# Exp of two expert gates as a power of e on GpSimd, with activation tables loaded early and one pass for two norms

## The diff under test

In the GELU and SwiGLU gates, Exp moves from ScalarE to GpSimd, as e raised to the logits. A one-column activation of Gelu or Silu at the head of the stage makes ScalarE load that table there. In GpSimd's program the power stands behind the third weight split of a GELU stage. The SwiGLU stage takes both norms from one pass of statistics, with one power of twice the width; its second transpose moves between the two halves of the first expert's products, and VectorE's product of the first hidden part moves behind the start of the softmax. The step that puts the core's own tokens first writes x in place, without the copy.

```diff
+        self.base = sb("base", [P, TB * NE])
+        self.warm = sb("warm", [P, 1])
...
+    def take_table(self, act, function):
+
+        act.activation(self.warm[:, :], self.mhalf[:, 0:1], function)
+
+    def exp(self, pool, n, ready, done):
+
+        pool.wait_ge(ready, 1)
+        pool.tensor_tensor(self.gates[1][:, 0:n], self.base[:, 0:n], self.gates[0][:, 0:n], ALU.pow).then_inc(done, 1)
...
+class NormPair:
...
+    def dve_first(self, eng, ch):
+        m, nt = self.m, self.tiles
+        for t in range(nt):
+            last = eng.bn_stats(m.stats[:, t, :], self.src[:, t, :])
+        ch.link(last)
+        for t in range(nt):
+            last = eng.bn_aggr(m.mv[:, t, :], m.stats[:, t, :])
+        ch.link(last)
+        eng.tensor_scalar(m.var[:, nt:2 * nt], m.mv[:, 0:nt, 1], 1 + LN_EPS, LN_EPS * LN_EPS, ALU.mult, ALU.add)
+        eng.tensor_scalar(m.var[:, 0:nt], m.mv[:, 0:nt, 1], 1.0, LN_EPS, ALU.mult, ALU.add).then_inc(m.ln_var, 1)
+
+        eng.wait_ge(m.ln_rstd, self.n + 1)
+        self.scale(eng, self.dst, 0)
+        eng.wait_ge(m.ln_norm, self.first + nt // HALF)
+
+    def dve_other(self, eng):
+        self.scale(eng, self.dst2, self.tiles)
+        eng.wait_ge(self.m.ln_norm, self.first + 2 * (self.tiles // HALF))
+
+    def scale(self, eng, dst, at):
+        m = self.m
+        for t in range(self.tiles):
+            last = eng.tensor_scalar(dst[:, t, :], self.src[:, t, :], m.mv[:, t, 0:1], m.rstd[:, at + t:at + t + 1],
+                                     ALU.subtract, ALU.mult)
+            if t % HALF == HALF - 1:
+                last.then_inc(m.ln_norm, 1)
+
+    def pool(self, eng):
+        m, n = self.m, 2 * self.tiles
+        eng.wait_ge(m.ln_var, self.n + 1)
+        eng.tensor_tensor(m.rstd[:, 0:n], m.var[:, 0:n], m.mhalf[:, 0:n], ALU.pow).then_inc(m.ln_rstd, 1)
...
# GeluMoe
     def pool(self, eng):
         self.norm.pool(eng)
-        for e, i in self.order():
+        for e, i in self.order()[:3]:
+            self.low(eng, e, i)
+        self.m.exp(eng, TB * NE, self.s.exp_in, self.s.exp)
+        for e, i in self.order()[3:]:
             self.low(eng, e, i)
...
     def act(self, eng):
         m, s = self.m, self.s
+        m.take_table(eng, ACT.Gelu)
         self.turn.act(eng)
         self.high(eng, 0, 0)
         self.high(eng, 1, 0)
         self.high(eng, 0, 1)
-        eng.wait_ge(s.exp_in, 1)
-        eng.activation(m.gates[1][:, 0:TB * NE], m.gates[0][:, 0:TB * NE], ACT.Exp).then_inc(s.exp, 1)
...
# SwigluMoe
     def pool(self, eng):
         self.norm.pool(eng)
-        self.norm2.pool(eng)
+        self.m.exp(eng, self.tiles * NE, self.s.exp_in, self.s.exp)
...
     def dve(self, eng, ch):
         m, s, nt = self.m, self.s, self.tiles
-        self.norm.dve(eng, ch)
+        self.norm.dve_first(eng, ch)
         self.split_weights(eng, 0)
         self.turn.wait(eng)
         eng.tensor_tensor(self.xl, m.xt[:, 0:self.n], self.xh.bitcast(F32), ALU.subtract).then_inc(s.x_split, 1)
-        self.norm2.dve(eng, ch)
+        self.norm.dve_other(eng)
         self.split_weights(eng, 1)
...
-        hidden(0)
-
...
         softmax_in(eng, ch, m, z3, nt, s.exp_in)
+        hidden(0)
         eng.wait_ge(s.exp, 1)
...
             for half, bank in ((0, 0), (1, 2)):
+                if e == 0 and half == 1:
+                    self.turn2.pe(eng)
...
         up(0)
-        self.turn2.pe(eng)
...
+        m.take_table(eng, ACT.Silu)
         self.turn.act(eng)
+        self.turn2.act(eng)
         silus(0)
-        self.turn2.act(eng)
-        eng.wait_ge(s.exp_in, 1)
-        z = slice(0, self.tiles * NE)
-        eng.activation(m.gates[1][:, z], m.gates[0][:, z], ACT.Exp).then_inc(s.exp, 1)
...
# OwnFirst
-        eng.scalar_tensor_tensor(out=front, in0=b, scalar=second, in1=front, op0=ALU.mult, op1=ALU.add)
-        ch.link(eng.scalar_tensor_tensor(out=back, in0=b, scalar=first, in1=back, op0=ALU.mult, op1=ALU.add))
-        ch.link(eng.tensor_copy(m.x[:, :, :], m.xn[:, :, :]))
+        ch.link(eng.scalar_tensor_tensor(out=a, in0=b, scalar=second, in1=front, op0=ALU.mult, op1=ALU.add))
+        ch.link(eng.scalar_tensor_tensor(out=b, in0=b, scalar=first, in1=back, op0=ALU.mult, op1=ALU.add))
```

More of the change, by code:

```diff
@@ L108, in __init__ @@
         self.mv = sb("mv", [P, TB, 2])
-        self.var = sb("var", [P, TB])
-        self.rstd = sb("rstd", [P, TB])
-        self.mhalf = sb("mhalf", [P, TB])
+        self.var = sb("var", [P, 2 * TB])
+        self.rstd = sb("rstd", [P, 2 * TB])
+        self.mhalf = sb("mhalf", [P, 2 * TB])
+        self.base = sb("base", [P, TB * NE])
+        self.warm = sb("warm", [P, 1])
         self.small = sb("small", [P, 64])
@@ L216, in pool, with __init__ @@
         eng.tensor_tensor(m.rstd[:, 0:nt], m.var[:, 0:nt], m.mhalf[:, 0:nt], ALU.pow).then_inc(m.ln_rstd, 1)
+class NormPair:
+    def __init__(self, m, src, dst, dst2, tiles):
+        self.m, self.src, self.dst, self.dst2, self.tiles = m, src, dst, dst2, tiles
+        self.n, self.first = m.n_ln, m.n_norm
+        halves = tiles // HALF
+        self.other = namedtuple("Other", "first tiles dst")(self.first + halves, tiles, dst2)
+        m.n_ln += 1
+        m.n_norm += 2 * halves
+    def dve_first(self, eng, ch):
[25 more added lines that the diff above has]
+        eng.tensor_tensor(m.rstd[:, 0:n], m.var[:, 0:n], m.mhalf[:, 0:n], ALU.pow).then_inc(m.ln_rstd, 1)
 class Turn:
@@ L288, in pool @@
         eng.memset(self.m.idle[:, :].bitcast(F32), 0.0)
+        eng.memset(self.m.base[:, :], float(np.e))
         eng.memset(self.m.mhalf[:, :], -0.5).then_inc(self.m.ready, 1)
@@ L633, in __init__ @@
         self.xh, self.xl = xh[:, 0:self.n], xl[:, 0:self.n]
-        self.norm = Norm(m, m.x, m.xn, tiles)
+        self.norm = NormPair(m, m.x, m.xn, m.xn2, tiles)
         self.turn = Turn(m, self.norm, [(m.xt[:, :], None, None), (xh, None, None)])
-        self.norm2 = Norm(m, m.x, m.xn2, tiles, twice=True)
-        self.turn2 = Turn(m, self.norm2, [(self.xa, "l3_s", "l3_b")])
+        self.turn2 = Turn(m, self.norm.other, [(self.xa, "l3_s", "l3_b")])
     def sync(self, eng):
```

## What the kernel has to compute

```python
def _L1_ffn_ref(x, w1, b1, w2, b2, w3, b3, gate_w, gate_b):          # NE = 8, TOP_K = 2
    gate_weights = jax.nn.softmax(x @ gate_w + gate_b, axis=-1)
    topk_vals, topk_idx = jax.lax.top_k(gate_weights, TOP_K)
    h = jax.nn.gelu(jnp.einsum('bse,neh->bsnh', x, w1) + b1, approximate=False)
    h = jax.nn.gelu(jnp.einsum('bsnh,nhk->bsnk', h, w2) + b2, approximate=False)
    expert_out = jnp.einsum('bsnh,nhe->bsne', h, w3) + b3
    gathered = jnp.take_along_axis(expert_out, topk_idx[..., None], axis=2)
    return jnp.sum(topk_vals[..., None] * gathered, axis=2)

def _L3_ffn_ref(x, ln_scale, ln_bias, gate_w, Wg, Wu, Wd, sWg, sWu, sWd):   # 8 experts, TOP_K = 2
    xn = (xf - mu) * jax.lax.rsqrt(var + LN_EPS) * ln_scale + ln_bias
    probs = jax.nn.softmax(xn @ gate_w.T, axis=-1)
    tk_probs, tk_idx = jax.lax.top_k(probs, TOP_K)
    tk_probs = tk_probs / (jnp.sum(tk_probs, axis=-1, keepdims=True) + EPS)
    w = jnp.sum(tk_probs[..., None] * onehot.astype(tk_probs.dtype), axis=1)
    out = _swiglu(xf, sWg, sWu, sWd)                # silu(x @ wg) * (x @ wu) @ wd
    for e in range(NUM_EXPERTS):
        out = out + w[:, e:e + 1] * _swiglu(xf, Wg[e], Wu[e], Wd[e])

x = x + 0.5 * _L1_ffn_ref(_layernorm(x), ...)       # around the attention of layer 1, twice
x = x + 0.5 * _L3_ffn_ref(_layernorm(x), ...)       # around the attention of layer 3, twice
```

## Baseline

| what | value |
|---|---|
| median of 3 runs | 917.11 us (917.03 to 917.85) |
| profiled execution, its own time | 922.33 us |
| span of its slowest core | 920.4 us (cores: 898.9 to 920.4) |
| PE busy | 804.0 us (87%) |
| DVE busy | 559.8 us (61%) |
| ACT busy | 436.6 us (47%) |
| POOL busy | 241.4 us (26%) |
| one table load of ScalarE | 1.28 us |
| copy of the own tokens (L2372), once | 0.43 us |
| the two GELU stages' Exp (L588) start at | 214.4 and 409.4 us |
| the two SwiGLU stages' Exp (L791) start at | 770.7 and 891.8 us |

### Profiler output for the unedited kernel

One profiled execution on the slowest core, in us unless ns is written; L12 is line 12 of the kernel. 1 busy time (PEld: TensorE's weight loads), 2 busy tenths in 40 slices (PEclk: granted clock), 3 DMA queues, 4 the chain that ended last, 5 costly groups with the idle time before them and its releaser, 6 DMA issues. The chain is left out here.

```text
span 920.4 us, 13836 instructions; the slowest of 8 cores (898.9 to 920.4 us)
## 1 busy us (share of the span) xinstructions
PE 804.0 (87%) x4613; PEld 573.0 (62%) x4613; DVE 559.8 (61%) x1425; ACT 436.6 (47%) x1022; POOL 241.4 (26%) x290
## 2 busy tenths in 40 slices
PE   4879899876989999969988998888788988987978
PEld 2436566555873366658865774478656756864757
DVE  4456667744446766625456884554568857755954
ACT  2357777416730166637647652200376603216942
POOL 1000000003215444543239740031396500000000
PEclk9665878997998999988999999688799998997999
DMA  4487999413113100031050301000512102200001
GB/s 139 133 233 240 258 325 322 136 27 114 47 57 114 48 2 2 1 140 46 1 179 19 87 18 41 0 1 2 132 57 78 34 1 88 70 4 0 2 26 35
DMA packets 32104, 75.05 MB, mean 82 GB/s; under 512 B 5009, under 2 KB 16289, under 8 KB 29730
## 3 DMA queue, kind: packets, MB, share of 16 engines
q1 hardware_dynamic: 32034, 74.16, 26.3%
HBM read 53.05 MB, written 21.10 MB: 81 GB/s over the span
## 5 line engine op out<-in xcount | busy, mean ns | idle before, releaser
L75 PE MATMUL bank<-parts 128*128 128x512 f32 (+1 forms) x346 | 144.0, 416 | 28.7 <-ACT arena L599 8.8
L76 PE MATMUL bank<-parts 128*128 128x512 f32 (+1 forms) x346 | 136.4, 394 | 0.0
L79 PE MATMUL bank<-parts 128*128 128x512 f32 (+1 forms) x346 | 136.0, 393 | 0.0
L1255 ACT ACTIVATE arena<-arena,small 128x512 f32<-128x512 f32 (+3 forms) x160 | 104.5, 654 | 65.6 <-DVE small L1242 65.3
L216 POOL TENSOR_TENSOR rstd<-var,mhalf 128x4 f32<-128x4 f32 (+1 forms) x15 | 14.5, 968 | 397.1 <-DVE var L202 397.1
L1242 DVE CUSTOM_DVE_ANT_0 arena<-bank,arena 128x512 f32<-128x512 f32 (+3 forms) x128 | 74.4, 583 | 52.7 <-PE bank L1229 45.5
L75 PEld LDWEIGHTS bank<-parts 128*128 128x128 f32 x346 | 67.6, 195 | 55.6 <-issue 23.6
L1287 PE MATMUL bank<-mats,arena 128*128 128x128 f32 x544 | 96.5, 312 | 1.5 <-ACT arena L1255 0.6
L1287 PEld LDWEIGHTS bank<-mats,arena 128*128 128x128 f32 x544 | 65.5, 155 | 38.2 <-issue 26.3
L79 PEld LDWEIGHTS bank<-parts 128*128 128x128 f32 x346 | 68.2, 197 | 14.3 <-DVE parts L681 0.5
L1301 DVE COPY arena<-bank 128x512 f32<-128x512 f32 (+2 forms) x112 | 70.3, 628 | 10.4 <-PE bank L1287 10.3
(11 more groups left out here) (316 smaller groups left out, 1500.2 us busy)
## 6 DMA issues: line engine op xcount, KB each, us to landing
shift<-arena SPq DMA_DIRECT2D x16, 1280.0 KB, 9.4
arena<-shift SPq DMA_DIRECT2D x16, 1024.0 KB, 10.1
arena<-in_l_w SPq DMA_DIRECT2D x68, 192.0 KB, 4.6
arena<-in_l_w SPq DMA_DIRECT2D x16, 514.0 KB, 6.2
arena<-in_l_w SPq DMA_DIRECT2D x9, 384.0 KB, 3.3
arena<-in_l_qk SPq DMA_DIRECT2D x8, 258.0 KB, 2.6
stacks<-in_stacks SPq DMA_DIRECT2D x1, 1280.0 KB
arena<-in_l_w SPq DMA_DIRECT2D x9, 128.0 KB, 2.0
```

The source lines that it names most:

```text
L75: pe.matmul(out, wh, xh, start=start, stop=False)
L76: pe.matmul(out, wl, xh, start=False, stop=False)
L79: return pe.matmul(out, wh, xl, start=False, stop=stop)
L1255: eng.activation(sc, sc, ACT.Exp, scale=-1.0, bias=self.at(self.stats, i), accum_out=self.sum_of(i)).then_inc(s.exp, 1)
```

## On the chip

Change in run time: +1.6%.

| | before | changed |
|---|---|---|
| median, first timing | 917.48 us (917.03 to 920.40) | 931.48 us (929.16 to 937.94); with a fourth run of 974.91 us, 934.71 us |
| changed / before, first timing | | 1.0161, 95% interval 1.0094 to 1.0228 |
| changed / before, second timing | | 1.0146, 95% interval 1.0034 to 1.0259 |
| profiled execution: span of the slowest core | 920.4 us | 929.6 us (cores 913.2 to 929.6) |
| PE / DVE / ACT / POOL busy | 804.0 / 559.8 / 436.6 / 241.4 us | 810.4 / 561.3 / 431.6 / 260.1 us |

Some executions have the cores of one die at a lower clock; they are left out of every ratio and mean here. The kernel became slower, by about 1.5%. On the chip of the first four experiments the kernel before took 924.6 us (median) and not 917.5 us, so those runs are told by their ratio to it.

What follows compares the result with a forecast made beforehand. The expert stages' serial chain, not TensorE's work, was taken as the bound. GELU -1.4, first SwiGLU +4.8 and second +1.3 us summed to +4.7 us, with a few tenths back from a table load: 921.5 us, range 916 to 926.

Steps and rivals of the forecast that it cites:

- the term for the two GELU stages: GELU stages: TensorE resumes about 4.3 us earlier, then stalls twice; 0.7 us gain kept per stage, -1.4 us together.
- The price of the power: GpSimd's pow: about 0.38 us plus 0.157 us per column, so 5.4 us for 32 columns and 2.9 us for 16.
- The early Gelu: First GELU stage: Exp and a table load leave the path ahead of Gelu; TensorE resumes about 4.3 us earlier.
- The first SwiGLU stage, +4.8 us: First SwiGLU stage: gate's input about 0.3 us earlier, Exp ends 5.2 us later, first down product waits: +4.8 us.
- the forecast's own terms (-0.43, -1 and +0.63 us): First SwiGLU gate's input: copy gone -0.43 us, second norm gone about -1, joint norm's pow from 4 to 8 columns +0.63.
- The second SwiGLU stage, +1.3 us: Second SwiGLU stage: gate's input 1.4 us earlier, Exp 2.7 us longer: +1.3 us.
- the terms named (-1 and +0.31 us): SwiGLU norms: second norm gone, about -1 us; joint norm's pow from 2 to 4 columns, +0.31 us.
- The way named to the other side: Wide pow takes about 1 us: GELU stages keep about 4 us each, SwiGLU stages gain some 1.5; about 907.5 us.

Runs made afterwards that it cites:

- second timing: The changed kernel once more, without an edit, beside the kernel before on the same chip: 1.0146 of before (1.0034 to 1.0259).
- the first four experiments: Changed kernel with multiplication for the power: 0.9874 of before; with Exp back on ScalarE: 0.995. Kernel before with GELU stages alone changed: 1.0027; with tiles alone: 1.0002.

## Looking back

### Why the forecast had the direction right and the size wrong

The forecast was 921.5 us, 4.7 us above before, within 916 to 926; measured were 931.5 us, 14 us above before, and a ratio of 1.5 to 1.6%. The step that failed is the term for the two GELU stages: two stalls of TensorE were priced by their length alone and a gain of 0.7 us was kept for each stage, and the stages became 1.2 and 1.4 us longer. In the first of them about half of the gain was there (0.36 us on the mean of the cores), but the half clock behind the second stall cost 1.6 us. The sum also had no term for what the slowest core lost outside the changed stages.

The main cause of the loss is the length of the power on GpSimd. Exp of 32 columns took 0.23 us on ScalarE, and e to the power of the same columns 5.4 to 5.8 us on GpSimd; for 16 columns it was 0.22 and 2.9 us. The gate's weights stand behind it, and TensorE stands behind the weights. With a multiplication in the power's place and nothing else altered (the softmax is then not computed), the kernel took 0.987 of the time before, where the changed kernel took 1.015 to 1.016; the four changed stages then lasted 218.9 us together against 238.4 us with the power and 230.7 us before.

1. *The price of the power, drawn as a straight line from 1, 2 and 4 columns: right.* Forecast 5.4 and 2.9 us, measured 5.43 to 5.82 and 2.90 us. The Trainium skill, in "GPSIMD Engine Reference", section "Performance versus the Vector engine", gives about 2.6 cycles per element for a two-input elementwise operation on GpSimd, and 4,497 ns for an add of 2,048 columns. That is an estimated 2.2 ns per column by the page, where the power took 157 ns. The multiplication took 0.25 to 0.64 us for 32 columns, so the trace agrees that a simple operation is far cheaper: the cost hangs on its function.

2. *The GELU stages, where 0.7 us of gain each were kept: wrong, in sign.* They cost +1.2 and +1.4 us (+2.1 and +1.7 us in a second profile). The early Gelu did what was said: TensorE resumed 3.4 us earlier on the slowest core and 3.4 to 5.1 us over the eight, for a forecast of about 4.3 us. But on the slowest core the softmax's weights were done 1.95 us late, not 0.7 us: the softmax resumed 0.94 us late, and one comparison of VectorE then took 1.45 us instead of 0.43 us while GpSimd caught up on two weight splits. VectorE splits the second expert's hidden part behind those weights. So the second expert's second product began 0.37 us later than before on this core; on the mean of the eight it began 0.36 us earlier. The second GELU stage was not taken apart in this way.

3. *The clock: no term of the sum had it, and it turned the sign.* In the first GELU stage the wait for that split was 2.9 to 3.0 us on all eight cores. Behind it the slowest core had a granted clock of 0.50 for 5.8 us, where it was 1.00 before, worth 2.9 us there. Six of the eight cores had a half clock of some length behind this wait and two kept 1.00; over the eight it was worth 1.6 us. The two without it were no shorter than before either (69.0 us on their mean, 68.6 us before), so there the late weights had used up the gain. In the first SwiGLU stage TensorE stood idle for 5.6 us on the slowest core, and 16 matmuls then took 3.75 us instead of 2.02 us. With the multiplication in place of the power both GELU stages were 4.5 us shorter than before, and in the first the clock was 1.00 on every core from 21 us behind the norm's power on, where the changed kernel had its second half clock.

4. *The first SwiGLU stage, +4.8 us: right in its total (+4.5), by two errors that cancel.* The gate's input was forecast 0.3 us earlier; the forecast's own terms (-0.43, -1 and +0.63 us) make 0.8 us, and it came 2.6 us earlier. Most of that is the new order: the second transpose, which now stands between the halves of the first expert's products, began 9.53 us into the stage instead of 12.33 us. So the weights were only 2.6 us late; the clock added 1.7 us.

5. *The second SwiGLU stage, +1.3 us: measured +0.6 us.* The gate's input was forecast 1.4 us earlier, where the terms named (-1 and +0.31 us) give 0.7 us. On the slowest core the power started 7.55 us behind the norm's power, where Exp started at 9.33 us, so 1.8 us earlier. Being 2.7 us longer, it put the first down product 0.9 us back there (14.13 for 13.23 us behind the norm's power). On three of the eight cores that product had started only at 14.4 to 14.5 us before, so they gained.

6. *The rest.* The changed stages sum to 7.7 to 9.2 us, not 4.7 us. That alone would have given 924.8 to 926.3 us, about the end of the range. The mean over the cores grew by 10.2 us, the slowest core by 14.0 and 14.8 us. The distance attention between the SwiGLU stages, untouched, was 1.5 us longer in both profiles of the changed kernel and in the kernel with the SwiGLU stages alone changed, 1.7 us in the kernel with the multiplication, and as before with Exp back on ScalarE; so this isn't the power's length. Its length goes with its granted clock: before, cores with a mean of 0.92, 0.90 and 0.81 took 66.4, 67.7 to 68.0 and 69.8 to 69.9 us, and after, six of eight cores had 0.85 and took 68.9 to 69.8 us. What moves that clock is open. How much of the remaining gap of the slowest core belongs to the change, and how much to the spread of few runs, is open too.

The way named to the other side, a wide power that takes about 1 us and a kernel of 907.5 us, did not occur as such; the multiplication of 0.25 to 0.64 us is its nearest test, and gave 1.3% below before, where that forecast was 1.0% below. So the direction was right by the mechanism that the forecast named, a long power ahead of the gate's weights; that the first SwiGLU stage came out at its forecast size was luck.

### What to carry to other kernels

Before an operation moves to an idle engine, its price has to be read at the width that it will have; three narrow ones in a trace give the slope, and here the slope decided. That the engine is idle is not enough either: a gate's Exp is short work with everything waiting for it, so here it belonged on the engine that answered fastest, even at the price of a table load. And a new stall of TensorE is to be priced with a range: its length, and on top of it a half clock, which followed on six of eight cores in the first GELU stage and on all eight in the first SwiGLU stage. One core's timeline shows one of these cases; the table of all cores shows what the stage costs.

### What the runs showed of the hardware

- GpSimd's power takes 0.38 us and 0.157 us per column from 1 to 16 columns. The widest, 32 columns, took 5.43 us in the SwiGLU stage (the line gives 5.40) and 5.81 and 5.82 us in the GELU stages. The multiplication of 32 columns took 0.25 us and 0.64 us in the same places, so the 0.4 us do not depend on the function. In the first GELU stage both began while VectorE was splitting a hidden part; that this is the cause was not tested.
- An elementwise VectorE operation of 256 columns took 0.43 us alone and 1.45 us while GpSimd split weights. Which access they contend for was not tested.
- The load of a table took 1.28 us in every place, and in the GELU stage before Gelu started 1.31 us behind Exp's end. The Trainium skill, in "ScalarE: Activation LUTs", section "What ACT_TABLE_LOAD costs", has 1283 ns for every set, and the trace agrees.
- Identical stages take one of a few lengths on different cores of one execution, and the lengths go with the granted clock: the distance attention took 66.4 us at a mean clock of 0.92, 67.7 or 68.0 us at 0.90 and 69.8 us at 0.81 before.
- The same stall of about 3 us was followed by about 6 us of half clock on two cores, by about 3.4 us of it on four, and by none on two, in one execution.
